# Latent attention: the mask added by TensorE, one VectorE instruction for lift and extreme, norms applied by ScalarE

**Profile.** How to read it: one execution, slowest core, us unless ns; L and a number is a source line. 1 busy time by engine, 2 the same in 40 slices (tenths; PEclk the granted TensorE clock), 3 DMA queues, 4 the chain that set the end, 5 groups by cost and what they waited for, 6 DMA issues and landing times. The chain is left out here.

```text
span 3849.8 us, 58770 instructions
## 1 busy us (share of the span) xinstructions
PE 3298.8 (86%) x18960; PEld 2565.1 (67%) x18963; DVE 2872.1 (75%) x5827; ACT 2586.6 (67%) x3859; POOL 1803.9 (47%) x1098
## 2 busy tenths in 40 slices
PE   6867724169999999999999999996888787899999
PEld 4645521147777777777777777774666566799999
DVE  4567889778878888788878888884878787474347
ACT  2334545458888988888988989993667676354443
POOL 0034420016655656565665656661767676260015
PEclk9989966589999999999999999997889898799999
DMA  1047800037888888897888989993559578542224
GB/s 52 0 84 130 149 28 1 1 112 143 151 145 153 156 146 150 147 158 143 160 148 148 161 147 164 166 167 74 99 99 180 107 130 156 172 159 92 75 84 146
DMA packets 1571485, 469.87 MB, mean 122 GB/s; under 512 B 1507318, under 2 KB 1565303, under 8 KB 1569911
## 3 DMA queue, kind: packets, MB, share of 16 engines
q1 hardware_dynamic: 1565047, 449.40, 61.1%
q0 software_dynamic: 6144, 16.79, 1.3%
HBM read 49.00 MB, written 39.58 MB: 23 GB/s over the span
## 5 line engine op out<-in xcount | busy, mean ns | idle before, releaser
L2330 DVE TENSOR_SCALAR_CACHE_REDUCE psum<-psum,d_conv_b 128x1024 f32<-128x1024 f32 x512 | 660.1, 1289 | 233.1 <-PE psum L2064 229.8
L2064 PE MATMUL psum<-d_KH,d_QH 128*128 128x512 f32 x2048 | 684.9, 416 | 20.3 <-DVE d_halves L2335 16.2
L2220 ACT ACTIVATE psum<-psum,d_neg_max 128x1024 f32<-128x1024 f32 x512 | 558.2, 1090 | 201.9 <-DVE psum L2330 192.8
L2335 DVE SCALAR_TENSOR_TENSOR d_halves<-psum,d_halves 128x1024 f16<-128x1024 f32 x512 | 625.3, 1221 | 39.4 <-ACT d_halves L2227 33.0
L2064 PE MATMUL psum<-d_KL,d_QH 128*128 128x512 f32 x2048 | 639.6, 394 | 0.0
L2064 PE MATMUL psum<-d_KH,d_QL 128*128 128x512 f32 x2048 | 637.2, 392 | 0.0
L2020 POOL TENSOR_TENSOR d_KC<-d_KC,d_tap_of 128x1024 f32<-128x1024 f32 x126 | 301.9, 2396 | 517.9 <-ACT d_tap_of L2209 517.9
L2227 ACT ACTIVATE d_halves<-psum 128x1024 f16<-128x1024 f32 x512 | 521.5, 1019 | 3.5
L2064 PEld LDWEIGHTS psum<-d_KH,d_QH 128*128 128x128 f32 x2048 | 359.9, 189 | 157.3 <-issue 67.6
L2064 PEld LDWEIGHTS psum<-d_KH,d_QL 128*128 128x128 f32 x2048 | 385.5, 188 | 88.3
L2064 PEld LDWEIGHTS psum<-d_KL,d_QH 128*128 128x128 f32 x2048 | 385.5, 188 | 87.9
(11 more groups left out here) (542 smaller groups left out, 7397.7 us busy)
## 6 DMA issues: line engine op xcount, KB each, us to landing
f_weights_raw<-in_L_ffn_packed_dram SPq DMA_DIRECT2D x10, 1088.0 KB, 14.7
f_tile<-expert_rows SPq DMA_DIRECT2D x71, 128.0 KB, 2.1
f_expert_out<-f_tile SPq DMA_DIRECT2D x71, 128.0 KB, 1.7
d_probsT<-d_halves SPq DMA_TRANSPOSE x512, 4.3
f_tile<-kept_rows SPq DMA_DIRECT2D x64, 128.0 KB, 2.1
expert_rows<-d_group_mixT SPq DMA_DIRECT2D x7, 1024.0 KB, 11.4
residual_stream<-in_x_dram SPq DMA_DIRECT2D x4, 1024.0 KB, 10.2
kept_rows<-f_tile SPq DMA_DIRECT2D x32, 128.0 KB, 1.7
```

Of the source, the lines that this page charges most:

```text
L2064: last = t.matmul(scores_at(u)[:, cols], q_part[:, ch, j * P:(j + 1) * P], k_part[hh % 2][:, ch, cols], start=k == 0, stop=k == 5)
L2220: a.activation(scores_at(u), scores_at(u), ACT.Exp, bias=neg_max[u % 2][:, 0:1], scale=-1.0, accum_out=sums[u // 4 % 4][:, u % 4, :]).then ...
L2330: v.tensor_scalar(scores_at(u), scores_at(u), conv_b[:, h:h + 1], None, ALU.subtract, ALU.min, accum_out=neg_max[u % 2][:]).then_inc(max_r ...
L2335: v.scalar_tensor_tensor(halves[u % 4][:, 1, :], scores_at(u), LIFT, halves[u % 4][:, 0, :], ALU.mult, ALU.subtract).then_inc(probs_low.se ...
```

**Timings so far.**

| what | value |
|---|---|
| time, median of 3 runs | 3861.76 us (3858.83 to 3863.97) |
| profiled execution | 3851.53 us, span 3849.8 us |
| TensorE busy | 3298.8 us, 86% of the span |
| VectorE busy | 2872.1 us, 75% |
| ScalarE busy | 2586.6 us, 67% |
| GpSimd busy | 1803.9 us, 47% |
| units of this stage | from 2732 us to about 3291 us |

**Computes.**

```python
def _L1_xattn_ref(x, latents, mask, ...):   # x: 77 context rows a batch, latents: 1024 rows a batch
    xn = layernorm(x, ln_x_g, ln_x_b)
    ln = layernorm(latents, ln_l_g, ln_l_b)
    q = ln @ W_q
    kv = jnp.concatenate([xn @ W_kv, ln @ W_kv], axis=1)
    k, v = (kv[..., :INNER], kv[..., INNER:])
    q, k, v = (to_heads(q), to_heads(k), to_heads(v))
    qn = rmsnorm(q, q_gamma) * SCALE
    kn = rmsnorm(k, k_gamma)
    sim = jnp.einsum('bhid,bhjd->bhij', qn, kn)
    sim = jnp.where(full_mask[:, None, None, :], sim, neg)
    attn = jax.nn.softmax(sim, axis=-1)
    out = jnp.einsum('bhij,bhjd->bhid', attn, v)
    ...
x = x + _L1_xattn_ref(ctx_1024, _layernorm(x, axis=-1), mask_BxS2_bk0, ...)
x = x + _L1_ffn_ref(_layernorm(x, axis=-1), ...)
```

**Modification.** The query is scaled by a negative factor, so the scores are negated; a seventh matmul per unit, of one partition, adds the raised mask to the last 78. One VectorE instruction adds the lift and takes the minimum. Both norms are applied by ScalarE as scale and offset, the offset being made by GpSimd in two small instructions a batch. The norm is taken in earlier units, the turns move from units 16 to 22 up to 10 to 16, and the values are made one tile at a time in units 18 to 28, two in unit 30, where two tiles at a time were made in units 24 to 30.

```diff
-        NORM_AT = {16 + 2 * k: k for k in range(4)}
-        VALUE_AT = {24 + 2 * k: k for k in range(4)}
+        NORM_AT = {10 + 2 * k: k for k in range(4)}
+        VALUE_AT = {18 + 2 * k: (k,) if k < 6 else (k, k + 1) for k in range(7)}
...
                     t.matmul(scores_at(u)[:, S:W], query, ctx_KH[:, b, h, :], start=True, stop=False)
-                    t.matmul(scores_at(u)[:, S:W], query, ctx_KL[:, b, h, :], start=False, stop=True)\
+                    t.matmul(scores_at(u)[:, S:W], query, ctx_KL[:, b, h, :], start=False, stop=False)
+                    t.matmul(scores_at(u)[:, S:W], ones_row[:], raised[:, b, :], start=False, stop=True)\
                         .then_inc(scored.sem, 1)
...
-                            multiply_v(b + 1, 2 * VALUE_AT[u])
-                            multiply_v(b + 1, 2 * VALUE_AT[u] + 1)
+                            for j in VALUE_AT[u]:
+                                multiply_v(b + 1, j)
...
-                        if b + 1 < B and 3 <= u < 10:
-                            rstd_step(b + 1, u - 3)
+                        if b + 1 < B and u in (3, 4):
+                            for step in range(3 * u - 9, 3 * u - 6):
+                                rstd_step(b + 1, step)
+                        if b + 1 < B and u == 5:
+                            rstd_step(b + 1, 6)
+                            offset_step(b + 1)
...
+                def apply(b, tile):
+                    a.wait_ge(n.turned.sem, n.turned.at(4 * b))
+                    a.wait_ge(offset_ready.sem, offset_ready.at(b))
+                    a.activation(n.xn[:, tile, :], X[:, TB * b + tile, :], ACT.Identity, bias=offset[:, tile:tile + 1],
+                                 scale=n.rstd[:, tile:tile + 1]).then_inc(n.normed.sem, 1)
...
-                    a.activation(probs[g % 3][:], scores_at(g), ACT.Exp, bias=neg_max[g % 2][:, 0:1],
+                    a.activation(probs[g % 3][:], scores_at(g), ACT.Exp, bias=neg_max[g % 2][:, 0:1], scale=-1.0,
                                  accum_out=sums[p % 2][:, i:i + 1]).then_inc(probs_ready.sem, 1)
...
                         exps(U * b + u)
                         high(U * b + u)
+                        if b + 1 < B and 7 <= u < 7 + TB // 2:
+                            apply(b + 1, 2 * (u - 7))
+                            apply(b + 1, 2 * (u - 7) + 1)
+                        if b and 20 <= u < 20 + TB:
+                            expert_apply(b - 1, u - 20)
...
                     v.wait_ge(scored.sem, scored.at(g + 1))
-                    v.tensor_tensor(scores_at(u)[:, S:W], scores_at(u)[:, S:W], lowered[:, b, :], ALU.add)\
-                        .then_inc(masked.sem, 1)
-                    v.wait_ge(masked.sem, masked.at(g + 1))
-                    v.tensor_reduce(own_neg_max[g % 2][:], scores_at(u), AXIS.X, ALU.max, negate=True)\
-                        .then_inc(own_max.sem, 1)
-                    v.wait_ge(own_max.sem, own_max.at(g + 1))
                     v.wait_ge(probs_ready.sem, probs_ready.at(g - 1))
-                    v.tensor_scalar(neg_max[g % 2][:], own_neg_max[g % 2][:], LIFT, None, ALU.add)\
-                        .then_inc(max_ready.sem, 1)
+                    v.wait_ge(max_ready.sem, max_ready.at(g))
+                    v.tensor_scalar(unused[:], scores_at(u), LIFT, None, ALU.add, ALU.min,
+                                    accum_out=neg_max[g % 2][:]).then_inc(max_ready.sem, 1)
...
-                        if b + 1 < B and 12 <= u < 12 + TB:
-                            apply(b + 1, u - 12)
-                        if b and 20 <= u < 20 + TB:
-                            expert_apply(b - 1, u - 20)
```

More of the change, by code:

```diff
@@ L2538, in stage_latent_attention @@
     scored = c("scored")
-    masked = c("masked")
-    own_max = c("own_max")
     max_ready = c("max_ready")
@@ L2551, in stage_latent_attention @@
     next_eps, next_rstd = c("expert_norm_eps"), c("expert_norm_rstd")
+    next_minus, next_offset = c("expert_norm_minus"), c("expert_norm_offset")
+    minus_ready, offset_ready = c("ln_minus_ready"), c("ln_offset_ready")
     added = c("added")
@@ L2565, in stage_latent_attention @@
         q_gamma, k_gamma = sb("q_gamma", [P, 1]), sb("k_gamma", [P, 1])
-        lowered = sb("lowered", [P, B, CT])
+        raised = sb("raised", [1, B, CT], F32R)
+        ones_row = sb("ones_row", [1, P], F32R)
         ctx_KH, ctx_KL = (sb(f"ctx_{k}", [P, B, H, CT], F32R) for k in ("KH", "KL"))
@@ L2582, in stage_latent_attention @@
         ctx_raw = nc.alloc_sbuf_tensor_at("e_ctx_raw", [Z, B, H, HD], F32, offset=v1_at)
-        own_neg_max = [sb(f"own_neg_max{i}", [P, 1]) for i in range(2)]
+        unused = sb("unused", [P, W], BF16)
         neg_max = [sb(f"neg_max{i}", [P, 1]) for i in range(2)]
@@ L2593, in stage_latent_attention @@
             rows = tmp("rows", [Z, B, D])
-            keep = tmp("keep", [P, Z * B // 4], I32)
+            keep = tmp("keep", [1, Z * B // 4], I32)
             stats, mv = tmp("stats", [Z, B, 6]), tmp("mean_var", [Z, B, 2])
@@ L2611, in _ @@
                                      (bo[:], row_broadcast(w["b_out"])),
-                                     (keep[:], row_broadcast(w["keep"]))):
+                                     (keep[:], row_broadcast(w["keep"], 1))):
                         sp.dma_start(dst, src).then_inc(loaded.sem, 16)
@@ L2645, in _ @@
                 def _(v):
-                    v.memset(lowered[:, :, Z:CT], NEG).then_inc(cleared.sem, 1)
+                    v.memset(raised[:, :, Z:CT].bitcast(F32), -NEG).then_inc(cleared.sem, 1)
+                    v.memset(ones_row[:].bitcast(F32), 1.0).then_inc(cleared.sem, 1)
                     v.memset(ctx_KH[:, :, :, Z:CT].bitcast(F32), 0.0).then_inc(cleared.sem, 1)
@@ L2676, in _ @@
                     v.wait_ge(loaded.sem, loaded.at(16 * LATER_LOADS))
-                    v.tensor_scalar(lowered[:, :, 0:Z], keep[:].bitcast(mybir.dt.uint8)
-                                    .rearrange("p (b z) -> p b z", b=B), -NEG, NEG, ALU.mult, ALU.add)\
+                    v.tensor_scalar(raised[:, :, 0:Z], keep[:].bitcast(mybir.dt.uint8)
+                                    .rearrange("p (b z) -> p b z", b=B), NEG, -NEG, ALU.mult, ALU.add)\
                         .then_inc(ctx_vec.sem, 1)
-                    v.tensor_scalar(q_gamma[:], q_gamma[:], float(HD) ** -0.5, None, ALU.mult).then_inc(ctx_vec.sem, 1)
+                    v.tensor_scalar(q_gamma[:], q_gamma[:], -float(HD) ** -0.5, None, ALU.mult).then_inc(ctx_vec.sem, 1)
                     assert done + 2 == 5 * B + 2
@@ L2762, in stage_latent_attention @@
         x_eps, x_rstd = sb("x_eps", [P, TB]), sb("x_rstd", [P, TB])
+        x_minus, x_offset = sb("x_minus", [P, TB]), sb("x_offset", [P, TB])
+        minus, offset = sb("ln_minus", [P, TB]), sb("ln_offset", [P, TB])
         SAVE_AT = {2 + 2 * k: k for k in range(4)}
@@ L2785, in value_bank @@
         def value_bank(b, j):
-            at = (6 + j % 2) * BANK if b == 0 else 7 * BANK + j % 2 * D
+            at = (6 + j % 2) * BANK if b == 0 else 7 * BANK + (D if j == TB - 1 else 0)
             return PS[:, at:at + D]
@@ L2795, in stage_latent_attention, with together @@
         STEPS = TB + 3
-        NORM_AT = {16 + 2 * k: k for k in range(4)}
-        VALUE_AT = {24 + 2 * k: k for k in range(4)}
+        NORM_AT = {10 + 2 * k: k for k in range(4)}
+        VALUE_AT = {18 + 2 * k: (k,) if k < 6 else (k, k + 1) for k in range(7)}
+        def together(j):
+            return TB if j >= TB - 2 else j + 1
         with nc.Block() as block:
@@ L2802, in _ @@
             def _(sp):
-                sp.wait_ge(cleared.sem, cleared.at(6))
+                sp.wait_ge(cleared.sem, cleared.at(7))
                 for g in range(ALL):
@@ L2878, in scores @@
                         t.wait_ge(v_low.sem, v_low.at(TB * (b + 1)))
-                        t.wait_ge(cleared.sem, cleared.at(3))
+                        t.wait_ge(cleared.sem, cleared.at(4))
                         t.wait_ge(ctx_vec.sem, ctx_vec.at(6 * B + 5))
@@ L2915, in project @@
                     if b + 1 < B and 2 * p + 6 in VALUE_AT:
-                        t.wait_ge(v_low.sem, v_low.at(TB * (b + 1) + 2 * VALUE_AT[2 * p + 6] + 2))
+                        t.wait_ge(v_low.sem, v_low.at(TB * (b + 1) + VALUE_AT[2 * p + 6][-1] + 1))
                     t.wait_ge(wo_scaled.sem, wo_scaled.at(1))
@@ L3003, in rstd_step, with offset_step @@
                         g.tensor_tensor(n.rstd[:], n.tmp3[:], n.tmp2[:], ALU.mult).then_inc(n.rstd_ready.sem, 1)
+                def offset_step(b):
+                    g.wait_ge(n.normed.sem, n.normed.at(TB * b))
+                    g.tensor_scalar(minus[:], n.mv[:, :, 0:1].rearrange("p t a -> p (t a)"), -1.0, 1.0, ALU.mult,
+                                    ALU.mult).then_inc(minus_ready.sem, 1)
+                    g.wait_ge(minus_ready.sem, minus_ready.at(b))
```

(54 more changed lines are left out.)

**After the run.** About level: a run takes 0.22% less time than it did.

The changed kernel takes 3854.15 us (median of 22 executions, 3845.11 to 3864.50), the kernel before, timed on the same chips, 3862.04 us (22 executions). The ratio is 0.9978, 95% interval 0.9971 to 0.9985: 8 us faster, where 25 us were forecast.

The account below looks back on a forecast made before the run. VectorE was taken to bound the middle units of latent attention, with the limit then moving to ScalarE. Batch gains of 7, 7, 7 and 4 us made 25 us, so 3837 us, range 3814 to 3857.

Parts of the forecast that it names:

- the relief of VectorE: Latent attention: less VectorE work saves about 0.35 us a unit with the gaps and 1.30 us for each norm tile.
- the limit of the middle units: Latent attention, middle units: VectorE is the limit, busy 19.01 of 20 us, ScalarE 16.20, TensorE 16.88.
- each unit's saved VectorE time counts: Latent attention: mask add and lift leave VectorE in every unit, saving about 0.35 us a unit with the gaps.
- the transposes leave little more: DMA transposes: little gain beyond 25 us, with a DMA share of 0.99 at 169 GB/s against 208 in the fastest stretches.
- The cost of the new reduction: VectorE, each unit: about 1.37 us, from 1.289 us for 1024 columns stretched to 1102, against 1.305 us of the old.
- TensorE's added matmul: TensorE, each unit: one more matmul of 78 columns, about 0.25 us, by its neighbour of 0.293 us.
- ScalarE's norm tile: ScalarE: 16 tiles a middle batch at about 0.4 us each, by its 128x256 copy of 0.367 us.
- ScalarE's forecast of 3.0 us a unit: ScalarE: about 2.6 us a unit before, 3.0 in a middle batch after; 92% busy, some 104 us against 111.
- the limit moves to ScalarE: Latent attention after the change: ScalarE bounds it, giving some 104 us where batch 1 took 111.
- a single value tile hides beneath the reduction: Units with values: one tile fits beneath the reduction, where two held back exponential and next mask; no separate size.
- The way to a slower kernel: Added matmul on the path in 128 units, ScalarE's norm tiles delaying exponentials: 32 us less 17, 3877 us; slower 0.10.
- 7, 7, 7 and 4: Gain by batch in us: 7 from each of the first three, 4 from the last without next norm; 25 together.

Follow-up runs that it names:

- the mask part alone: Kernel before with only the mask by TensorE and lift and minimum in one VectorE instruction; norms, turns, values as before: 3866.43 us, ratio 0.9995.

**Why the prediction was too large by a factor of three.**

The main cause: the relief of VectorE, which was to bring most of 25 us, brought next to nothing, because TensorE and the transposes stood right behind it and the change gave TensorE 0.36 us more a unit; what was gained, 8 us, came with the value tiles made one at a time. Three numbers show what brought the gain. With the mask part alone the kernel before took 0.9995 (0.9980 to 1.0010) of its time. With the whole change but values in pairs it took 1.0000 (0.9986 to 1.0014). With the whole change it took 0.9978 (0.9971 to 0.9985). In profiles the stage's stretch, from its first exponential to its last, goes from 555.8 us to 552.9 with the mask part, back to 555.8 with norms and turns moved too, and to 548.3 with single value tiles; each is one execution.

A fourth number shows what stood in the way. With each transpose cut to half its blocks the kernel before took 533.0 us in the stretch; the changed one with the same cut and without the mask matmul (the mask is then added nowhere) took 515.1 us (0.9931, 0.9906 to 0.9956, and 0.9878, 0.9851 to 0.9905, of the time before). With both out of the way the change is worth 17.9 us, not 7.5.

The direction came out right by luck in good part: the term that the forecast rested on paid next to nothing, and the gain came from the value tiles, which it named as part of the same gain without a price of their own.

Point by point (a unit is 128 query rows with one head; a batch has 32 of them, a pair is two, and a turnover lies between batches):

- The forecast took VectorE for the limit of the middle units. In batch 1 of the kernel before VectorE was busy for 20.42 of 21.41 us in units 12 to 18, and these fell from 21.2 to 19.4 us a batch. But the norm work that left them went into units 6 to 12, which rose from 19.2 to 21.1 us, so nothing was gained over the two together.
- That each unit's saved VectorE time counts was wrong: units 0 to 6 went from 19.3 to 19.1 us. With half the blocks of each transpose left out they took 17.4 us in the kernel before and 16.5 in the changed one, so the transposes held them up. The prediction had said only that beyond its 25 us the transposes leave little more. TensorE was not far behind: its granted clock was 0.67 of full speed in these units of batch 1, between its levels of 1.2 and 2.4 GHz, after the last 20.20 us of the turnover, in which it was busy for 12.46 us. With the transposes halved, at 0.67 again, it was busy for 16.27 of 16.41 us.
- The cost of the new reduction, forecast at 1.37 us, came out at 1.302 + 0.083 = 1.385 us, 0.31 us less than the three instructions that it replaced. This step was right.
- TensorE's added matmul, forecast at 0.25 us, takes 0.36 us: 0.23 us for itself, and 0.13 us because the load behind the last key no longer starts 0.11 us after it. Its one-row weight load takes 194 ns, and a full one of 128 rows beside it 208 ns. The Trainium skill, in "TensorE: Matmul & The Clock Gate", section "LDWEIGHTS (loading the stationary operand)", says that a weight load takes its time by columns and not by rows; by that the one-row load here should be about as long as a full one, and the trace agrees.
- ScalarE's norm tile, forecast at 0.4 us from a copy of 0.367 us, measured 0.586 us. The Trainium skill, in "ScalarE: Activation LUTs", section "Rules for kernel authors", budgets about 0.3 us an instruction and 0.83 ns an element, which would give an estimate of 0.51 us for 256; the trace is above it.
- ScalarE's forecast of 3.0 us a unit does not come out of its own terms: sixteen tiles of 0.4 us over 32 units are 0.2 us, which on 2.6 us makes 2.8. In batch 1 ScalarE was busy for 82.10 us before and 88.91 us after, 2.65 and 2.87 us for each of 31 units.
- The step that failed was "the limit moves to ScalarE", and the sum built on it, 7 us a batch; TensorE's added matmul was named, but stands in that sum at no cost. ScalarE, supposed to be 92% busy, was busy for 88.91 of 105.07 us of batch 1 (85%), and TensorE for 98.14 (93%), up from 90.24 of 107.84. From unit 12 on the limit moved to TensorE: in units 16 to 31 of batch 0 it was busy for 49.48 of 50.48 us, with 6.72 us of work in pairs of 6.72 us, against 39.71 us for ScalarE. Giving both norms back to VectorE left units 18 to 31 as they were, 20.5 and 23.7 us against 20.9 and 23.7, and made the stretch 9.1 us longer. Taking the mask matmul away made it 5.5 us shorter, and 13.7 us shorter where the transposes were halved. So TensorE and the transposes lie close together, and relief of one alone shows little.
- Units 6 to 12 lost 1.9 us a batch, which the forecast had not seen (3.5, 2.0 and 0.05 us in batches 0, 1 and 2). With half the transposes they took 16.9 us in the kernel before and 21.5 in the changed one, and 22.8 with the mask matmul left out as well, so neither causes it. With the mask part alone they took 18.6 us, and with norms and turns moved too 21.1. Batch 3, which prepares no next batch, took 18.4 us there in the changed kernel. So it is the next batch's work, moved into these units. That it is the eight norm tiles on ScalarE is argued, not shown: ScalarE was busy there for 19.75 of 21.47 us in batch 1, from 14.72 of 19.47, but TensorE rose as well, from 16.12 to 19.82 us, and moving one tile to each unit made the stretch 10.6 us longer, with waits of its own.
- That a single value tile hides beneath the reduction, where two held back the exponential and the next mask, agrees with the traces: pairs of units with one tile took 6.72 us, with two 7.94 in the changed kernel and 7.81 before, and units 24 to 31 fell from 26.2 to 23.7 us. With the values in pairs they went to 26.9 us. That run also gathered the values in fewer units, so how much is due to single tiles and how much to the wider spread stays open.
- The way to a slower kernel named TensorE's added matmul on the path in all 128 units. It was on the path, but not with its whole price: leaving it out gave back 5.5 us, not 32.
- By batch the gain was 1.3, 2.8, 2.3 and 3.0 us where 7, 7, 7 and 4 were forecast, less 1.8 us in the turnovers. The last batch, which has no next norm and no next values, came nearest; with the mask part alone it gained 2.4 us, so there the relief of VectorE did pay.

**What to carry to other kernels.**

Before the time of a relieved engine is booked as gain, every other engine and queue is to be summed over one period of the loop, with the work that the change adds: here TensorE's pair of units came to 6.72 us and its transposes to 2 x 2.87 us, against pairs of 6.8 us in units 18 to 24 before. A filler made in smaller pieces can gain by the stall it no longer makes: here a pair with two value tiles took 7.8 to 7.9 us and one with a single tile 6.72. Where two limits lie close together, an experiment that relieves only one understates it; relieve both: here 13.7 us against 5.5.

**What the runs showed of the hardware.**

- A matmul of one partition and 78 columns, added behind the last key, moved TensorE's next loads by 0.36 us; a second one with the same stationary operand moved them by 0.11 us. Around them consecutive loads stood 0.11 or 0.23 us apart.
- ScalarE's scale and offset of 128x256 from SBUF to SBUF took 586 ns in the mean, its copy of the same shape out of PSUM 366 ns.
- Transposes of 18 blocks occupied SyncE's queue for 2.77 us (median), of 9 blocks for 1.29 us.
